# Selective-scan and gated 2:4 feed-forward block: the D*u term, a residual and a rounding rest computed on TensorE, with a new step order

**Profile.** One profiled execution on the slowest core, in us unless ns is written; L12 is line 12 of the kernel. 1 busy time (PEld: TensorE's weight loads), 2 busy tenths in 40 slices (PEclk: granted clock), 3 DMA queues, 4 the chain that ended last, 5 costly groups with the idle time before them and its releaser, 6 DMA issues. The chain is left out here.

```text
span 220.1 us, 3279 instructions
## 1 busy us (share of the span) xinstructions
PE 179.1 (81%) x1086; PEld 126.8 (58%) x1086; DVE 178.5 (81%) x295; ACT 131.3 (60%) x248; POOL 128.3 (58%) x120
## 2 busy tenths in 40 slices
PE   8369645796574499996899999579999998999891
PEld 7235332453231269673567885535769865899681
DVE  0578999999999999799998997997989979333921
ACT  3575299958536928989956589757446970113300
POOL 2503466599978949989885994999544631100000
PEclk9856978599766599999999999955999999999998
DMA  5219994984089000300069610000001000010001
GB/s 142 87 57 242 299 404 156 211 171 97 6 182 203 0 0 22 78 0 0 2 147 214 151 23 0 0 1 0 4 0 48 3 0 0 0 51 0 1 0 51
DMA packets 7969, 16.80 MB, mean 76 GB/s; under 512 B 1160, under 2 KB 5776, under 8 KB 7184
## 3 DMA queue, kind: packets, MB, share of 16 engines
q1 hardware_dynamic: 7808, 16.57, 29.5%
q10 hardware_dynamic: 144, 0.02, 0.1%
HBM read 13.84 MB, written 1.18 MB: 68 GB/s over the span
## 5 line engine op out<-in xcount | busy, mean ns | idle before, releaser
L426 POOL TENSOR_TENSOR prod<-state,bc_all 128x512 f32<-128x512 f32 x64 | 82.7, 1306 | 28.8 <-DVE state L706 27.3
L706 DVE TENSOR_TENSOR_SCAN state<-decay,drive 128x512 f32<-128x512 f32 x64 | 77.5, 1214 | 0.2
L475 ACT ACTIVATE decay<-delta_d,a_neg 128x255 f32<-128x255 f32 x96 | 40.8, 467 | 10.9 <-DVE state L706 9.9
L812 PE MATMUL y_ps<-prod,gather 128*64 128x256 f32 x256 | 41.3, 430 | 6.7 <-POOL prod L426 6.6
L630 DVE TENSOR_TENSOR drive<-du_ps,bc_all 128x512 f32<-128x512 f32 x64 | 42.6, 678 | 1.2 <-PE du_ps L878 0.9
L917 PE MATMUL work<-xnt_lo,up_hi 128*128 128x256 f32 x120 | 35.5, 296 | 0.0
L917 PE MATMUL work<-xnt_hi,up_lo 128*128 128x256 f32 x120 | 33.9, 283 | 0.0
L917 PE MATMUL work<-xnt_hi,up_hi 128*128 128x256 f32 x120 | 33.9, 282 | 0.0
L812 PEld LDWEIGHTS y_ps<-prod,gather 128*64 128x64 f32 x256 | 16.6, 148 | 22.1 <-POOL prod L426 11.0
L917 PEld LDWEIGHTS work<-xnt_lo,up_hi 128*128 128x128 f32 x120 | 22.9, 191 | 5.0 <-issue 4.6
L917 PEld LDWEIGHTS work<-xnt_hi,up_lo 128*128 128x128 f32 x120 | 22.9, 191 | 0.0
(11 more groups left out here) (111 smaller groups left out, 260.0 us busy)
## 6 DMA issues: line engine op xcount, KB each, us to landing
bc_all<-bc_rows_dram SPq DMA_DIRECT2D x6, 1024.0 KB, 9.6
delta_d<-sp_abs SPq DMA_DIRECT2D x12, 128.0 KB, 2.4
x_sb<-in_x_dram SPq DMA_DIRECT2D x4, 256.0 KB, 12.4
bc_all<-bc_rows_dram SPq DMA_DIRECT2D x2, 512.0 KB, 10.0
up_raw<-in_w_gate_dram SPq DMA_DIRECT2D x1, 1024.0 KB, 12.5
up_raw<-in_w_up_dram SPq DMA_DIRECT2D x1, 1024.0 KB, 14.5
down_sb<-in_w_down_dram SPq DMA_DIRECT2D x1, 1024.0 KB, 16.8
bc_all<-bc_rows_dram SPq DMA_DIRECT2D x2, 384.0 KB, 6.9
```

The costliest lines, as they stand in the source:

```text
L426: pool.tensor_tensor(prod[:, n % N_PROD], state[:, n % N_STATE], bc_all[:, b % 2, 1, step[2] % NH][:, None].broadcast_to([P, 2, L]), ALU.m ...
L475: last = act.activation(decay[n % N_DECAY][:, r, 1:L], steps[:, 1:L], ACT.Exp, scale=a_neg[:, 2 * c + r, np:np + 1])
L706: dve.tensor_tensor_scan(state[:, n % N_STATE].rearrange("p a t -> p (a t)"), decay[n % N_DECAY][:].rearrange("p a t -> p (a t)"), drive[: ...
L812: last = pe.matmul(y_ps[HALF * r:HALF * r + HALF, c], gather[:], prod[:, n % N_PROD, r], start=(np == 0), stop=(np == NH - 1), tile_positi ...
```

**Old kernel.**

| what | value |
|---|---|
| time, median of 3 runs (lowest, highest) | 220.44 us (220.29, 224.34) |
| the profiled execution: own time, span | 221.87 us, 220.1 us |
| mean granted TensorE clock of it | 0.887 |
| TensorE matmul busy | 179.1 us (81%) |
| VectorE busy | 178.5 us (81%) |
| ScalarE busy | 131.3 us (60%) |
| GpSimd busy | 128.3 us (58%) |

**Task.**

```python
# the scan block, hidden_states = ctx, z = layernorm(x)
x = einsum('ed,bld->bel', in_proj_w, hidden_states)
u = silu(causal_conv4(x, conv_w) + conv_b)
x_dbl = einsum('ke,bel->bkl', x_proj_w, u)         # dt_lo, B, C
delta = softplus(dt_proj_w @ dt_lo + dt_proj_b)
A = -exp(A_log)
state = state * exp(delta * A) + (delta * u) * B   # along the 256 tokens
y = sum_n(state * C) + D * u
y = y * silu(z)
# the whole
x = x + tanh(g_xattn) * scan_block(ctx, layernorm(x))
n = layernorm(x)
h = silu(n @ w_gate) * (n @ w_up)
h = keep_2_largest_of_each_4(h)
x = x + tanh(g_ffn) * (h @ w_down)
```

**Modification.**

- `y_ps` now starts with a matmul of a diagonal matrix (D times tanh of the gain) with `u`; the scale of the C rows of the projection takes tanh of the gain too, so the sum is already scaled. What was an add on VectorE and a multiply on GpSimd per half of a batch (8 of each) is one multiply on VectorE, straight from `y_ps`.
- Residual of batches 0 to 2: x is added on TensorE by a product with the identity into the same bank, and ScalarE copies the bank to `x2`. Batch 3 keeps its add on VectorE.
- `xnt_lo` of batches 0 to 2: TensorE forms the row again and subtracts `xnt_hi` by a product with minus the identity; ScalarE copies it. Batch 3 keeps the subtraction on VectorE.
- The copy of `low` for batches 1 to 3 is made by ScalarE.
- 14 small matmuls of zeros are added while the first batch is prepared.
- The step order (`PLACED`) is a new one; among others, batch 3's second half of `wins` stands behind two of its `down` groups, and the last two `down` groups are swapped.

```diff
@@ -37,6 +37,7 @@
 WARM = 26
+WARM_AGAIN = (8, 6)
 SMALL = C * (TAPS + 4) + 2 * C * NH
@@ -51,61 +52,59 @@
...
-    ("norm", 1): dict(V=40.1, A=38.15), ("residual", 1): dict(T=37.1, V=37.2, G=35.5),
-    ("finish", 3, 0): dict(V=61.75, G=66.8), ("finish", 3, 1): dict(V=67.01, G=74.05), ("flush",): dict(T=65.65),
-    ("compare", 2, 1): dict(A=76.25, V=66.35), ("residual", 3): dict(T=66.62, V=70.15, G=77.2),
-    ("down", 2, 1, 0): dict(T=70.52), ("norm", 3): dict(A=74.35, V=70.55), ("normed", 3): dict(T=70.83, A=77.55, V=74.6),
-    ("wins", 3, 0, 0): dict(V=91.35, T=87.3), ("compare", 3, 1): dict(A=118.15, V=96), ("up", 3, 2): dict(T=80.9, V=83.85),
-    ("result", 3, 0): dict(V=101.85, S=80), ("down", 3, 0, 1): dict(T=129.65), ("down", 3, 1, 1): dict(T=98.1),
+    ("norm", 1): dict(V=37.05, A=37.12), ("residual", 1): dict(T=35.95, V=36.9, G=35, A=35.1),
+    ("finish", 3, 1): dict(V=72.75), ("flush",): dict(T=66.45), ("wins", 2, 0, 0): dict(T=65.05, V=67.35),
+    ("residual", 3): dict(T=69.12, V=75.25, G=68.45), ("down", 2, 1, 0): dict(T=77.52), ("norm", 3): dict(A=76.4, V=75.3),
+    ("normed", 3): dict(T=74.13, A=79.6, V=75.6), ("down", 2, 0, 0): dict(T=69.65), ("wins", 2, 1, 0): dict(T=67.6, V=73.2),
+    ("gate", 3, 3): dict(T=84.1, A=133.25), ("wins", 3, 0, 0): dict(V=89.05, T=88.3),
+    ("down", 3, 0, 1): dict(T=115.8), ("down", 3, 1, 1): dict(T=127.05), ("result", 3, 1): dict(V=123.55, S=113.95),
+    ("rest", 0): dict(T=23.67, A=23.46), ("rest", 1): dict(T=39.75, A=39.46), ("rest", 2): dict(T=56.2, A=58.26),
...
@@ -114,8 +113,8 @@
-    steps = [((T, A), ("load",)), ((G, V), ("masks",)), ((T, A, V), ("conv", 0)), ((A,), ("gate_in", 0)), ((T, A, V), ("x_dbl", 0)),
-             ((S,), ("bc", 0)), ((T,), ("step", 0)), ((A, V), ("softplus", 0)), ((A,), ("tables",)), ((G,), ("taps",)),
+    steps = [((T, A), ("load",)), ((G, V), ("masks",)), ((T, A, V), ("conv", 0)), ((T,), ("warm", 0)), ((A,), ("gate_in", 0)), ((T, A, V), ("x_dbl", 0)),
+             ((S,), ("bc", 0)), ((T,), ("step", 0)), ((T,), ("warm", 1)), ((A, V), ("softplus", 0)), ((A,), ("tables",)), ((G,), ("taps",)),
              *(((T,), (kind, 0, 0)) for kind in ("spread_delta", "spread")), ((T,), ("spread_delta", 0, 1)),
@@ -199,6 +198,9 @@
+        skip_g = sb("skip_g", [P, C])
+        skip_diag = sb("skip_diag", [P, C, P])
+        minus_r = sb("minus_r", [P, P], F32R)
@@ -425,12 +428,6 @@
                                        bc_all[:, b % 2, 1, step[2] % NH][:, None].broadcast_to([P, 2, L]), ALU.mult).then_inc(prod_ready, 1)
-                elif kind == "finish":
-                    n = C * b + step[2]
-                    pool.wait_ge(skip_added, n + 1)
-                    pool.wait_ge(z_ready, b + 1)
-                    pool.tensor_tensor(mixed[:, step[2]], mixed[:, step[2]], z_gate[:, b % 2, step[2]],
-                                       ALU.mult).then_inc(mixed_ready, 1)
                 elif kind == "context":
@@ -485,6 +482,10 @@
                     act.activation(minus_b[:], ident[:], ACT.Copy, scale=-1.0).then_inc(masks_cast, 1)
+                    act.activation(minus_r[:], ident[:], ACT.Copy, scale=-1.0).then_inc(masks_cast, 1)
+                    act.wait_ge(skip_ready, 1)
+                    for c in range(C):
+                        act.activation(skip_diag[:, c], ident[:], ACT.Identity, scale=skip_g[:, c:c + 1]).then_inc(masks_cast, 1)
                 elif kind == "conv":
@@ -498,6 +499,11 @@
                         act.activation(gains[:], gains_sb[:], ACT.Tanh).then_inc(gains_ready, 1)
+                        act.wait_ge(gains_ready, 1)
+                        act.wait_ge(proj_loaded, 32)
+                        act.activation(xproj_t[:, :, NS:2 * NS], xproj_t[:, :, NS:2 * NS], ACT.Identity,
+                                       scale=gains[:, 0:1]).then_inc(proj_scaled, 1)
+                        act.activation(skip_g[:], skip_sb[:], ACT.Identity, scale=gains[:, 0:1]).then_inc(skip_ready, 1)
                     if b >= 3:
@@ -563,10 +569,15 @@
                     if b:
+                        act.activation(low[:, b % 2], bank[2 * NS:2 * NS + DR, 0], ACT.Copy).then_inc(low_ready, 1)
                         act.wait_ge(bc_stored[b - 1], 16)
                     act.activation(bc_rows[:], bank[0:2 * NS, 0], ACT.Copy).then_inc(bc_read, 1)
                     if b == 0:
                         act.preload_act_table_set("natural_log_exp_and_others")
+                elif kind == "residual":
+                    bank = has(act, step)
+                    act.wait_ge(z_ready, b + 1)
+                    act.activation(x2[:, b], bank[:], ACT.Copy).then_inc(x2_ready, C)
                 elif kind == "norm":
@@ -580,6 +591,9 @@
                     act.activation(xnt_hi[:], bank[:], ACT.Copy).then_inc(xnt_hi_ready, 1)
+                elif kind == "rest":
+                    act.wait_ge(rest_ready, b + 1)
+                    act.activation(xnt_lo[:], work[BANK["normed", b][0]][:], ACT.Copy).then_inc(xnt_lo_ready, 1)
                 elif kind == "gate":
@@ -714,20 +728,17 @@
                     dve.wait_ge(summed, NH * (n + 1))
-                    dve.wait_ge(u_ready, b + 1)
+                    dve.wait_ge(z_ready, b + 1)
                     if b:
-                        has(dve, ("normed", b - 1))
-                    dve.scalar_tensor_tensor(mixed[:, c], u[:, b % 3, c], skip_sb[:, c:c + 1], y_ps[:, c], ALU.mult,
-                                             ALU.add).then_inc(skip_added, 1)
+                        dve.wait_ge(rest_ready, b)
+                    dve.tensor_tensor(mixed[:, c], y_ps[:, c], z_gate[:, b % 2, c], ALU.mult).then_inc(mixed_ready, 1)
                 elif kind == "residual":
-                    bank = has(dve, step)
-                    dve.wait_ge(gains_ready, 1)
-                    dve.wait_ge(x_loaded[b], 16)
-                    for c in range(C):
-                        last = dve.scalar_tensor_tensor(x2[:, b, c], bank[:, c], gains[:, 0:1], x_sb[:, b, c],
-                                                        ALU.mult, ALU.add)
-                        last.then_inc(x2_ready, 1)
+                    if b == B - 1:
+                        bank = has(dve, step)
+                        dve.wait_ge(x_loaded[b], 16)
+                        for c in range(C):
+                            dve.tensor_tensor(x2[:, b, c], bank[:, c], x_sb[:, b, c], ALU.add).then_inc(x2_ready, 1)
                     dve.wait_ge(x2_ready, C * (b + 1))
@@ -802,15 +813,19 @@
                 c, np = divmod(k, NH)
+                if np == 0:
+                    pe.wait_ge(masks_cast, 5)
+                    pe.wait_ge(u_ready, b + 1)
+                    pe.wait_ge(*((mixed_ready, C * b + c) if n else (pos_ready, C)))
+                    for r in range(2):
+                        pe.matmul(y_ps[HALF * r:HALF * r + HALF, c], skip_diag[:, c, HALF * r:HALF * r + HALF], u[:, b % 3, c],
+                                  start=True, stop=False, tile_position=(0, HALF * r))
                 pe.wait_ge(prod_ready, n + 1)
                 if n == 0:
                     pe.wait_ge(masks_ready, 3)
-                    pe.wait_ge(pos_ready, C)
-                if np == 0 and n:
-                    pe.wait_ge(skip_added, C * b + c)
                 for r in range(2):
                     last = pe.matmul(y_ps[HALF * r:HALF * r + HALF, c], gather[:], prod[:, n % N_PROD, r],
-                                     start=(np == 0), stop=(np == NH - 1), tile_position=(0, HALF * r))
+                                     start=False, stop=(np == NH - 1), tile_position=(0, HALF * r))
                 last.then_inc(summed, 1)
@@ -820,6 +835,11 @@
                         pe.matmul(work[1][:, 0, 0:P], warm[:], warm[:], start=True, stop=True)
+                elif kind == "warm":
+
+                    pe.wait_ge(*((tapped[0][1], 1) if b == 0 else (exp_ready, 1)))
+                    for _ in range(WARM_AGAIN[b]):
+                        pe.matmul(work[1 - b][:, 0, 0:P], warm[:], warm[:], start=True, stop=True)
                 elif kind == "conv" and b == 0:
@@ -844,6 +864,7 @@
                         pe.wait_ge(proj_loaded, 32)
+                        pe.wait_ge(proj_scaled, 1)
                         pe.wait_ge(u_first, 1)
@@ -888,9 +909,15 @@
                     bank = take(step)
+                    if b < B - 1:
+                        pe.wait_ge(x_loaded[b], 16)
                     for lt in range(C):
                         for c in range(C):
-                            last = pe.transpose(bank[:, lt, c * P:(c + 1) * P], mixed[:, c, lt * P:(lt + 1) * P], ident[:])
+                            cols = slice(c * P, (c + 1) * P)
+                            last = pe.matmul(bank[:, lt, cols], mixed[:, c, lt * P:(lt + 1) * P], ident[:], start=True,
+                                             stop=(b == B - 1))
+                            if b < B - 1:
```

(87 more changed lines are left out.)

**Forecast.** VectorE was taken to set the pace from about 18 to 184 us, TensorE close behind. Savings of 9.3 us against 2.3 us of costs (TensorE 1.6, ScalarE 0.7) took 220.4 us to 213.4 us, range 209.0 to 217.5 us.

**After the run.** The edit cost 2.0% of the run time.

| | before | changed |
|---|---|---|
| median (lowest, highest) | 220.64 us (220.29, 224.34) | 224.83 us (224.64, 225.72) |
| ratio to before, 95% interval | | 1.0203 [1.0166, 1.024] |
| span of the profiled execution | 220.1 us | 222.9 us |
| TensorE matmul busy | 179.1 us | 189.9 us |
| VectorE busy | 178.5 us | 173.6 us |

The changed kernel is 2% slower; a gain of 7 us was forecast. The ratio leaves out the run of 224.34 us, in which the chip was in a slower state.

A forecast was written before the change was run, and what follows sets the result against it.

The forecast's parts named there:

- TensorE's products: Residual adds, rests and diagonal products: 5.2 us at full clock, mostly in TensorE's free time; about 1.6 us lands after 145 us.
- what leaves VectorE leaves the time: From about 18 to 184 us VectorE sets the pace, so work and waits taken from it were credited as time saved.
- 6.1 us of its work: VectorE loses three residual adds (2.8 us), three `xnt_lo` subtractions (2.1 us) and three copies of `low` (1.2 us).
- 1.5 us of waits: Of the 5.1 us in which VectorE waited for `xnt_hi`, 1.5 us was counted as returned.
- ScalarE's copies: ScalarE stands twice more between scan and feed-forward products of each batch, copies queued behind decays: 0.7 us taken off the gain.
- the new order was given no term: For step order the sum held only a guessed gain of about 0.5 us, for the swapped last steps.
- The warmed start: At the kernel's start: a gain of about 0.5 us, a guess.
- The GpSimd multiply of 0.74 us: At the end, between the last sum and the transposes: this multiply goes, counted among the savings.
- The swapped last steps: At the kernel's end: a gain of about 0.5 us, a guess.
- The rival named: TensorE limits the second half; half clock makes 5.2 us cost 10, relay delays gate products: about 223 us; no own chance.

**Why the prediction was wrong.**

The prediction was 213.4 us; measured were 224.83 us, 2.0% slower than before. The time went up because the new step order alone costs 6.7 us (3.05%), more than VectorE's relief gives back (4.1 us), and TensorE's products, larger than forecast, add about 2 us.

**The main cause is the step order.** The old operations under the new order took 227.13 us, 3.05% [2.71, 3.40] more than before. New operations in that order without TensorE's products took 223.33 us (1.17% more), and with them 224.83 us (2.03% more). So in the new order, along this path: order +6.7 us, relief and copies -4.1 us, products +1.9 us, together 4.5 us. The split is rough: each of the last two terms is known to about 1.3 us, the places of some old steps in the new order were set by hand, and the complete kernel was measured at another time than the other two, each against the kernel before.

**How the order costs.** It costs in two places. Between first and last scan VectorE's idle time went from 10.1 to 16.5 us. It waited 5.0 us for the spread of du on TensorE and 4.9 us in scans; a scan waited 2.39 us because ScalarE, which makes its decay, stood 3.29 us before a convolution that TensorE had further back in its queue. The old operations in the new order show the same waits (4.2 and 5.1 us). With three of TensorE's steps moved forward and nothing else changed, the kernel took 222.65 us, 0.61% over before in place of 2.03%. With the intervals that is between 0.8 and 2.0 of the 2.03 points, so these places in the queue are a good part of the loss. The other place is behind the last scan. The pieces of the profiled executions (us; one execution each, and the one without products was 1.9 us under its median):

| kernel | to the first scan | first to last scan | to the last transposes | to the end |
|---|---|---|---|---|
| before | 18.7 | 156.9 | 15.7 | 28.8 |
| old operations, new order | 19.2 | 161.0 | 17.1 | 28.0 |
| new operations, new order, no products | 19.0 | 155.4 | 17.2 | 28.1 |
| changed kernel | 19.0 | 157.7 | 18.2 | 28.0 |
| changed kernel, three steps moved | 19.1 | 155.4 | 18.2 | 28.0 |

In the third piece TensorE is busy 17.37 of 18.15 us in the changed kernel and 14.69 of 15.65 us before. About 1.4 us of the growth come with the order and 0.9 us with the products, and the three moves leave it as it is. No run changed only that piece, so what in the order causes its share stays open.

**Step that failed: "what leaves VectorE leaves the time".** The prediction took VectorE, busy 27.97 of 30 us, as the pace up to 184 us, and credited 6.1 us of its work, 1.5 us of waits and 0.7 us for the multiply of GpSimd, less 0.7 us for ScalarE's copies: 7.6 us. The relief was real: 5.7 us less work in the scans, and the waits for `xnt_hi` ended there. In the new order it was worth 4.1 us, about half of what was credited. In the old order with hand-set copies nothing of it showed: without TensorE's products the kernel was 2.26% slower than before. A busy share of 93% did not make VectorE the only limit. The feed-forward part runs as a chain TensorE, ScalarE, VectorE beside it, and once VectorE was ahead it waited for that chain (3.7 us and 2.2 us in the run with the three moves), and behind the last scan 3.7 us for TensorE's products.

**Step that failed: the new order was given no term.** The sum had the durations of what was added and taken, and 0.5 us for the order of the last steps. Almost every place in the queues had changed, and that was worth 6.7 us, more than any term of the sum.

**Mis-sized term: TensorE's products.** They were put at 5.2 us. At full clock a residual takes 2.02 us (0.66 us of transposes before), a rest 1.29 us, a pair of diagonal products up to 0.58 us. That makes 3 x 1.36 + 3 x 1.29 + 8 x 0.55, or 12.4 us, an estimate from these rows; the matmul busy time rose by 10.8 us, the 14 small matmuls included, at a higher granted clock (0.916 against 0.887). The prediction took the price of transposes, one instruction of 0.11 us each, for float32 products, which are two instructions and 0.22 us; and it divided the time of twelve instructions by twelve products, when each product was two. The 0.22 us are 4.1 cycles of the 2.4 GHz clock for each of 128 columns. The Trainium skill, FP8 and Floating Point Precision, section TensorE Precision Notes, says that true float32 takes four passes through the array; the trace agrees.

**What the products cost depends on the order.** In the new order they cost about 2 us. In the old order with VectorE's relief they cost 7.7 us (1.0576 against 1.0226), and a like load with nothing taken from VectorE cost 12 us (232.49 us, 1.0529). The granted clock does not explain the difference: between the scans it rose by about as much in both orders (0.87 to 0.91 in the new, 0.87 to 0.92 in the old). The prediction put most of the products into TensorE's free time; for the bare load in the old order there was little such time where it stood, since VectorE waits for the transposes right behind (6.9 us for the residual, where it was 1.8 us, and 6.0 us for the rows, where it was 2.3 us). So the new order has more room for the products, and pays for it by the waits above.

**ScalarE's copies** were put at 0.7 us. In the old order with hand-set places, one copy of a residual began 1.6 us after its bank was full, and VectorE idled 3.59 us behind it. Their cost in the changed kernel was not measured by itself.

**The small terms.** The warmed start (0.5 us forecast) gave nothing: the granted clock from 10 to 20 us was 0.53 against 0.50, and the first scan began at 19.0 us, 0.3 us later. A higher clock did not help there either: in the run with the bare load it was 1.00 in that stretch, and the first scan began at 19.6 us. The GpSimd multiply of 0.74 us went, but from the end of VectorE's step to the residual's products of batch 3 it took 0.8 us, where it was 0.9 us, since TensorE now had its `wins` products to do first and then waited for VectorE's `h_kept`. The swapped last steps gave 1.3 us in the stores (2.2 us from the last addition to the end, 3.5 before), and 0.8 us from the last transposes to the end; 0.5 us were forecast.

**The rival named** was TensorE as the limit of the second half, at 223 us. It came near the time. Its mechanism is in part what the traces show: TensorE fills the stretch behind the last scan. The half clock that it counted on did not come there: from 90 us on the profile of the changed kernel shows the clock at nine tenths or more, and between first and last scan it was 0.91, where it was 0.88 before.

**What to carry to other kernels.**

When a diff moves steps between engines and also lays all queues anew, the sum of durations is not the forecast: each queue is in order, so one early wait for a late producer blocks all that stands behind it, and an engine busy for 93% can give back in waits what it was relieved of. Cost a float32 matmul by its own rows, never by those of a transpose, and look at what waits right behind it. Cross the two halves of such a change (old work in the new order, new work in the old) before either is blamed.

**What was not expected of the hardware.**

- A float32 product shows as two matmul instructions of 0.11 us each for 128 columns at full clock, a float32 transpose as one, and a product of the rounded type (`xnt_hi`) adds only 0.06 us.
- 14 extra matmuls of zeros between 6 and 14 us hardly changed the clock: 0.53 against 0.50 from 10 to 20 us. Two kernels without them had 0.56 (the old operations in the new order) and 1.00 (the old order with the added load) there.
